# Packing the last MLP chunk of two batches side by side in TensorE's array, with new orders and PSUM banks

**Profiler page.** One profiled execution on the slowest core, in us unless ns is written; L12 is line 12 of the kernel. 1 busy time (PEld: TensorE's weight loads), 2 busy tenths in 40 slices (PEclk: granted clock), 3 DMA queues, 4 the chain that ended last, 5 costly groups with the idle time before them and its releaser, 6 DMA issues.

```text
span 647.0 us, 22112 instructions
## 1 busy us (share of the span) xinstructions
PE 596.0 (92%) x7327; PEld 438.8 (68%) x7328; DVE 532.3 (82%) x1559; ACT 488.3 (75%) x1143; POOL 404.7 (63%) x1100
## 2 busy tenths in 40 slices
PE   6668779999999989999999999999999999999876
PEld 1235557777777766777777777777777777777665
DVE  2565888888999999989789898888999999988631
ACT  1134558788899888979877778787899999988763
POOL 3332455456666777665666665555788899996441
PEclk7756999999999999989999999999999999999999
DMA  8923112122222222212112211312211221000000
GB/s 250 287 74 121 58 30 53 52 69 86 59 59 59 58 59 79 72 59 58 59 59 59 58 59 42 102 40 58 60 57 60 57 60 31 4 13 6 12 29 27
DMA packets 29444, 41.95 MB, mean 65 GB/s; under 512 B 5514, under 2 KB 27146, under 8 KB 29334
## 3 DMA queue, kind: packets, MB, share of 16 engines
q1 hardware_dynamic: 27510, 38.35, 20.1%
q10 hardware_dynamic: 1824, 2.19, 1.1%
HBM read 38.34 MB, written 1.40 MB: 61 GB/s over the span
## 4 chain that ended last, share of the span: by engine, by line
PE 65%; DVE 16%; issue 7%; POOL 6%; DMA 3%; ACT 1%; SPq 1%; DVEq 0%; POOLq 0%; ACTq 0%
PE bank L807 10%; PE bank L738 9%; PE bank L821 8%; PE bank L655 7%; PE bank L698 5%; DVE mx L1328 4%; PE bank L682 4%; PE bank L721 4%; PE bank L668 3%; PE bank L808 3%; DVE qkT L1320 2%; DVE qkT L1313 2%; PE bank L775 2%; PE bank L774 2%; PE bank L751 2%
## 5 line engine op out<-in xcount | busy, mean ns | idle before, releaser
L965 ACT ACTIVATE e<-bank 128x512 f32<-128x512 f32 x256 | 138.5, 597 | 49.6 <-PE bank L721 49.2
L1328 DVE TENSOR_REDUCE mx<-bank 128x4 f32<-128x512 f32 x256 | 167.3, 680 | 8.6 <-PE bank L698 6.4
L821 PE MATMUL bank<-w,gT 128*128 128x144 f32 (+1 forms) x640 | 106.2, 299 | 0.9 <-ACT gT L1017 0.9
L807 PE MATMUL bank<-h2A,wa 128*128 128x256 f32 x320 | 97.0, 395 | 1.6 <-ACT h2A L991 1.6
L1608 POOL TENSOR_TENSOR m<-mx,zeros 128x16 bf16<-128x16 f32 x64 | 16.0, 249 | 123.5 <-DVE mx L1328 123.4
L821 PEld LDWEIGHTS bank<-w,gT 128*128 128x128 f32 (+1 forms) x640 | 85.0, 190 | 8.3 <-ACT gT L1017 1.9
L738 PE MATMUL bank<-e,v 128*32 128x128 f32 x2048 | 84.6, 284 | 1.2 <-DVE mx L1328 0.6
L1593 POOL TENSOR_TENSOR stack<-rem,stack 128x144 bf16<-128x144 f32 x128 | 66.5, 520 | 16.0 <-ACT stack L944 16.0
L738 PEld LDWEIGHTS bank<-e,v 128*32 128x32 f32 x2048 | 49.2, 111 | 28.5 <-issue 21.5
L655 PE MATMUL bank<-wa,hA 128*128 128x432 f32 x128 | 64.2, 585 | 0.5 <-ACT hB L901 0.3
L698 PE MATMUL bank<-qkT 60*128 60x128 bf16 x1024 | 46.8, 221 | 14.4 <-DVE qkT L1313 12.9
(11 more groups left out here) (150 smaller groups left out, 1472.8 us busy)
## 6 DMA issues: line engine op xcount, KB each, us to landing
mod<-mod_scratch SPq DMA_DIRECT2D x60, 432.0 KB, 4.6
wa<-in_wcat SPq DMA_DIRECT2D x4, 576.0 KB, 6.0
qkT<-mT SPq DMA_DIRECT2D x128, 6.0 KB
mod<-in_wcat SPq DMA_DIRECT2D x4, 432.0 KB, 6.5
mod<-mod_scratch ACTq DMA_DIRECT2D x4, 432.0 KB, 5.6
ws_raw<-in_wlast SPq DMA_DIRECT2D x4, 414.6 KB
w<-in_w2cat SPq DMA_DIRECT2D x4, 360.0 KB, 6.7
out_x<-x SPq DMA_DIRECT2D x8, 144.0 KB, 1.9
```

Of the source, the lines that this page charges most:

```text
L807: pe.matmul(dst, wa[:, w, cols], h2A[:, par, :], start=True, stop=False)
L821: mm = pe.matmul(bank[W_BANK][:, u * C:(u + 1) * C], gT[0:k, par, c, u * T:(u + 1) * T], w2[0:k, w, c, :], start=(c == 0), stop=(c == FC - 1))
L965: act.activation(e[:, par, g * GRP:(g + 1) * GRP, :], bank[K_BANK[par][g]][:], ACT.Exp, scale=float(D) ** -0.5).then_inc(e_rdy[g], 1)
L1328: dve.tensor_reduce(mx[:, par, g * GRP:(g + 1) * GRP], bank[S_BANK[par][g]][:].rearrange("p (h k) -> p h k", k=T), AX_X, ALU.max).then_inc ...
```

**Starting point.**

| | before |
|---|---|
| median of 3 executions | 646.15 us (645.62 to 646.55) |
| the profiled execution's own time | 648.77 us |
| its span in the trace | 647.0 us |
| PE busy | 596.0 us, 92% of the span |
| DVE busy | 532.3 us, 82% |
| ACT busy | 488.3 us, 75% |
| POOL busy | 404.7 us, 63% |
| chain that ended last | PE 65%, DVE 16%, issue 7%, POOL 6% |
| mean granted TensorE clock | 0.962 |

**Reference program.**

```python
h = modulate(norm(x), shift_msa, scale_msa)
x = x + gate_msa * attention(h)              # 16 heads of 9 channels; blocks 1 and 3 also norm q and k
h = modulate(norm(x), shift_mlp, scale_mlp)
x = x + gate_mlp * (gelu(h @ W_fc1 + b_fc1) @ W_fc2 + b_fc2)   # 144 -> 576 -> 144
```

**Change tried.** The last chunk of `fc1` becomes four matmuls of 128 columns and 64 output rows: batch 0 of the pair goes to output partitions 0 to 63 and batch 1 to 64 to 127, by `tile_position`. GELU of that chunk covers 128 partitions by 128 columns in place of 64 by 256. In `fc2` each batch has a PSUM bank of its own, the bias enters by a bfloat16 matmul of its own for each batch, from a constant stationary tile, and the last chunk of both batches is two matmuls, one from rows 0 to 63 and one from rows 64 to 127. `gate2` on DVE becomes two operations, one for each bank. The second weight matrix's last chunk is stored twice, once in each half of the partitions. Nearly all PSUM banks are assigned anew, the waits that follow from that are rewritten (two of the new ones are shown), and the order of calls on TensorE, ScalarE, VectorE and GpSimd is changed; `values(b, 0)` and `values(b, 1)` now stand next to each other. TensorE's order is shown whole, VectorE's only at its start.

```diff
 QKV, FC1, PROJ, ADA = 0, 3 * C, 3 * C + FF, 4 * C + FF
-SCOLS = FC1 + FC * P
+B2 = FC1 + FF
+SCOLS = B2 + C
 WCOLS = ADA
...
-HT_BANK = 6, 3
+HT_BANK = 4, 6
 QKV_BANK = 1, 0
-TQ_BANK = 7, 3
-TK_BANK = 6, 4
-MT_BANK = 6, 7
-AV_BANK = 1, 6
+TQ_BANK = 2, 4
+TK_BANK = 7, 6
+MT_BANK = 5, 7
+AV_BANK = 3, 5
 OB_BANK = 4, 7
-OT_BANK = 5, 5
-PJ_BANK = 6, 0
-S_BANK = (3, 7, 4, 6), (5, 7, 3, 4)
-K_BANK = (3, 6, 7, 4), (5, 3, 2, 7)
-T2_BANK, W_BANK = 4, 2
-F_BANK = 2, 5, 2
+OT_BANK = 4, 1
+PJ_BANK = 2, 0
+S_BANK = (2, 3, 4, 6), (6, 3, 7, 4)
+K_BANK = (3, 6, 5, 7), (5, 3, 2, 7)
+W_FIRST = 0
+T2_BANK = 3
+W_BANK = (2, 5)
+F_BANK = 6, 2, 5
 KT_DVE = (0,)
...
                 pe.wait_ge(gate2_rdy, p + 1)
 
-            of_pair = (T2_read, f0_read, f1_read, f2_read, w_read)
+            def wB_read(p):
+                pe.wait_ge(gate2_rdy, p + 1)
+
+            of_pair = (T2_read, f0_read, f1_read, f2_read, w_read, wB_read)
 
...
+            def wB_after(p):
+                after((k2_read, 2 * p + 6), (f2_read, p), (mT_read, 2 * p + 6), (av_read, 2 * p + 5),
+                      (k0_read, 2 * p + 5), (wB_read, p - 1))
...
-                dst = bank[F_BANK[c // 2]][:, (c % 2) * 2 * T:(c % 2 + 1) * 2 * T]
                 cols = slice(FC1 + c * P, FC1 + (c + 1) * P)
-                pe.matmul(dst, wa[:, w, cols], h2A[:, par, :], start=True, stop=False)
-                pe.matmul(dst, ws[:, w, cols], h2B[:, par, :], start=False, stop=True).then_inc(fc1_pe[c], 1)
+                if c < FC - 1:
+                    dst = bank[F_BANK[c // 2]][:, (c % 2) * 2 * T:(c % 2 + 1) * 2 * T]
+                    pe.matmul(dst, wa[:, w, cols], h2A[:, par, :], start=True, stop=False)
+                    pe.matmul(dst, ws[:, w, cols], h2B[:, par, :], start=False, stop=True).then_inc(fc1_pe[c], 1)
+                    return
+                cols = slice(FC1 + c * P, FC1 + FF)
+                for weights, of, first in ((wa, h2A, True), (ws, h2B, False)):
+                    for u in range(2):
+                        mm = pe.matmul(bank[F_BANK[2]][FL * u:FL * (u + 1), 0:T], weights[:, w, cols],
+                                       of[:, par, u * T:(u + 1) * T], start=first, stop=not first,
+                                       tile_position=(0, FL * u))
+                mm.then_inc(fc1_pe[c], 1)
 
             def fc2(p, u, chunks):
 
                 if not is_pair(p):
                     return
                 par, w = p % 2, p // PAIRS % 2
-                if u == 0 and 0 in chunks:
-                    w_after(p)
+                dst = bank[W_BANK[u]][:, 0:C]
+                if 0 in chunks:
+                    (w_after if u == W_FIRST else wB_after)(p)
+                    pe.matmul(dst, busy[0:KS, 0:P], ws[:, w, B2:B2 + C], start=True, stop=False)
+                pe.wait_ge(gelu_rdy[chunks[0] // 2], p + 1)
                 for c in chunks:
-                    if u == 0 and c % 2 == 0:
-                        pe.wait_ge(gelu_rdy[c // 2], p + 1)
-                    k = P if c < FC - 1 else FL + 1
-                    mm = pe.matmul(bank[W_BANK][:, u * C:(u + 1) * C], gT[0:k, par, c, u * T:(u + 1) * T],
-                                   w2[0:k, w, c, :], start=(c == 0), stop=(c == FC - 1))
-                if u == 1 and FC - 1 in chunks:
-                    mm.then_inc(fc2_pe, 1)
+                    pe.matmul(dst, gT[:, par, c, u * T:(u + 1) * T], w2[:, w, c, :], start=False, stop=False)
+
+            def fc2_last(p):
+
+                if not is_pair(p):
+                    return
+                par, w = p % 2, p // PAIRS % 2
+                pe.wait_ge(gelu_rdy[2], p + 1)
+                for u in range(2):
+                    r = slice(FL * u, FL * (u + 1))
+                    mm = pe.matmul(bank[W_BANK[u]][:, 0:C], gT[r, par, FC - 1, 0:T], w2[r, w, FC - 1, :],
+                                   start=False, stop=True)
+                mm.then_inc(fc2_pe, 1)
 
             for t in range(NP + 7):
-                proj(2 * t - 7)
                 key_scores(2 * t - 5, 0)
                 query_scores(2 * t - 4, 1)
                 key_scores(2 * t - 5, 1)
                 qkv_mm(2 * t - 1)
-                values(2 * t - 5, 0)
                 query_scores(2 * t - 4, 0)
                 oT_tr(2 * t - 6)
+                tk(2 * t - 3)
+                values(2 * t - 5, 0)
+                values(2 * t - 5, 1)
                 h2T(t - 5)
-                values(2 * t - 5, 1)
                 tq(2 * t - 3)
+                ob(2 * t - 5)
+                proj(2 * t - 6)
                 fc1(t - 5, 0)
-                ob(2 * t - 5)
+                mT_tr(2 * t - 4)
                 fc1(t - 5, 1)
                 fc1(t - 5, 2)
-                mT_tr(2 * t - 4)
-                tk(2 * t - 3)
                 fc1(t - 5, 3)
+                query_scores(2 * t - 3, 1)
                 fc1(t - 5, 4)
-                proj(2 * t - 6)
-                query_scores(2 * t - 3, 1)
                 query_scores(2 * t - 3, 0)
-                fc2(t - 5, 0, (0, 1, 2))
+                fc2(t - 5, 0, (0, 1))
+                key_scores(2 * t - 4, 1)
+                fc2(t - 5, 0, (2, 3))
                 key_scores(2 * t - 4, 0)
-                fc2(t - 5, 0, (3, 4))
+                fc2(t - 5, 1, (0, 1))
+                hT(2 * t)
+                fc2(t - 5, 1, (2, 3))
                 oT_tr(2 * t - 5)
-                fc2(t - 5, 1, (0, 1, 2))
-                hT(2 * t)
-                key_scores(2 * t - 4, 1)
+                hT(2 * t + 1)
+                mT_tr(2 * t - 3)
+                fc2_last(t - 5)
                 values(2 * t - 4, 0)
-                hT(2 * t + 1)
-                fc2(t - 5, 1, (3, 4))
-                mT_tr(2 * t - 3)
                 values(2 * t - 4, 1)
                 tk(2 * t - 2)
                 tq(2 * t - 2)
                 ob(2 * t - 4)
                 qkv_mm(2 * t)
+                proj(2 * t - 5)
...
-                    m = P if k < 2 else FL
-                    cs = slice(2 * k, min(2 * k + 2, FC))
-                    width = 4 * T if k < 2 else 2 * T
                     if p < 2:
                         act.wait_ge(ada_mod, 4)
                     act.wait_ge(fc1_pe[min(2 * k + 1, FC - 1)], p + 1)
                     ge(act, fc2_pe, p - 1)
-                    act.activation(gT[0:m, p % 2, cs, :], bank[F_BANK[k]][0:m, 0:width],
+                    to = gT[:, p % 2, 2 * k:2 * k + 2, :] if k < 2 else gT[:, p % 2, FC - 1, 0:T]
+                    act.activation(to, bank[F_BANK[k]][:, 0:4 * T if k < 2 else T],
                                    ACT.Gelu_apprx_tanh if p < 2 * PAIRS else ACT.Gelu).then_inc(gelu_rdy[k], 1)
 
...
-            dve.memset(o[:, :, C + 1:2 * P], 0.0)
-            dve.memset(gT[FL:FL + 1, :, FC - 1, :], 1.0).then_inc(set_ones, 1)
+            dve.memset(o[:, :, C + 1:2 * P], 0.0).then_inc(set_ones, 1)
...
-                    dve.tensor_tensor(gated2[:], bank[W_BANK][:, 0:2 * C].rearrange("p (u c) -> p u c", u=2),
-                                      mod2[:, 2 * j:2 * j + 2, GATE:GATE + C], ALU.mult).then_inc(gate2_rdy, 1)
+                    for u in range(2):
+                        i = dve.tensor_tensor(gated2[:, u, :], bank[W_BANK[u]][:, 0:C],
+                                              mod2[:, 2 * j + u, GATE:GATE + C], ALU.mult)
+                    i.then_inc(gate2_rdy, 1)
...
             for t in range(NP + 7):
                 modulate1(2 * t)
                 divided(2 * t - 6)
-                query_stack(2 * t - 4)
+                modulate1(2 * t + 1)
+                gate(2 * t - 7)
+                stats2(2 * t - 8)
                 modulate2(2 * t)
-                gate(2 * t - 7)
-                modulate1(2 * t + 1)
+                maxima(2 * t - 4, 2)
                 maxima(2 * t - 4, 3)
-                stats2(2 * t - 8)
-                maxima(2 * t - 4, 2)
-                first_slots(2 * t - 3)
-                modulate2(2 * t + 1)
...
-        for c in range(FC):
-            m = P if c < FC - 1 else FL
-            w2cat[l, 0:m, c, :] = w[c * P:c * P + m]
-        w2cat[l, FL, FC - 1, :] = f(row[9])
+        for c in range(FC - 1):
+            w2cat[l, :, c, :] = w[c * P:(c + 1) * P]
+        for u in range(2):
+            w2cat[l, u * FL:(u + 1) * FL, FC - 1, :] = w[(FC - 1) * P:FF]
+        b2[l] = f(row[9])
 
     wlast = np.zeros((L, KS, SCOLS), np.float32)
     wlast[:, 0:6 * CR, 0:PROJ] = np.tile(wcat[:, P:C, 0:PROJ], (1, 6, 1))
     wlast[:, 6 * CR:KS, 0:PROJ] = wcat[:, C:C + 1, 0:PROJ]
+    wlast[:, 6 * CR:KS, B2:SCOLS] = b2
...
```

More of the change, by code:

```diff
@@ L496, in hT_after @@
                 if b % 2 == 0:
-                    after((k1_read, b - 4), (pj_read, b - 6), (mT_read, b - 4), (av_read, b - 5),
-                          (s3_read, b - 4), (tk_read, b - 4), (hT_read, b - 2))
-                else:
-                    after((k0_read, b - 5), (s2_read, b - 4), (tq_read, b - 4), (s0_read, b - 5),
```

(221 more changed lines are left out.)

32 lines of the change are left out of this document (13 added, 19 removed).

**Forecast.** TensorE was taken to set the pace mid-kernel, except where VectorE holds it. Packing's 9 to 13 us over 32 pairs, about a third lost where VectorE is full, left about 8 us saved: 638 us, range 627 to 650.

**After the run.** Run time went up by 1.3%.

The changed kernel takes 655.04 us (median of 4, 653.41 to 655.89) where the kernel before takes 646.34 (median of 4, 645.62 to 646.55): a ratio of 1.0134 with a 95% interval of 1.0109 to 1.0159, so **slower by 1.3%**, clear of the noise. The profiled execution took 654.57 us; that of before, 648.77, was the longest of its kernel, so the two profiles show 5.8 of the 8.7 us.

A forecast was written before the change was run, and what follows sets the result against it.

The forecast's parts named there:

- TensorE sets the pace, except where VectorE is full: Mid-kernel, TensorE is busy 98.12 and 93.43 of 100 us, VectorE 94.42 in the latter; less MLP TensorE time shortens steps.
- The packing saves 0.28 to 0.42 us a pair, 9 to 13 us in all: In the MLP on TensorE: savings from both packed last chunks less the bias matmuls, over 32 pairs.
- the last `fc1` chunk: In the MLP: 0.54 us a pair unpacked, 0.27 to 0.34 packed, saving 0.20 to 0.27.
- the last `fc2` chunks: In the MLP: about 0.27 us per batch unpacked, 0.27 to 0.35 for both packed halves, saving 0.20 to 0.27 a pair.
- The two bias matmuls: In fc2 on TensorE: two matmuls of 144 columns give back 0.12 us a pair of the saving.
- The new orders I count as neutral: Across the engines' call orders: no net effect; the largest wait they could remove or enlarge is 12.9 us.
- the largest wait of the kernel before (12.9 us): On TensorE: the scores' wait for the copied transposes, 12.9 us, which the new orders could remove or enlarge.
- About a third of the saving is lost where VectorE is full: Where VectorE is full, about a third is lost and the second gate operation adds to VectorE; about 8 us remain.
- The strongest way to end slower: Orders and banks tie TensorE to VectorE's or ScalarE's reads: 0.5 us over 32 steps less 8 saved; any slower result 0.20.

**Why the prediction was wrong.**

The forecast was 638 us, with 627 to 650 as its range; the kernel took 655.04, slower by 1.3%.

**The main cause.** The new orders and PSUM banks cost about 17 us, twice what the packing saves. With the packing undone and the rest of the change kept (the orders, the banks, the second gate operation), the kernel takes 663.08 us, against 646 before. Of the loss in the changed kernel the largest single part is one wait: TensorE's first query-score call of a step writes a PSUM bank that VectorE's division of an earlier batch must have read, and that division stands behind a modulation. With the two swapped, and nothing else, the kernel takes 647.35 us; with the division one place later, 661.77. Bank, division and modulation stood like that before too, where the call waited instead for VectorE's copy of the transposes behind the division. The new order moved that copy and one operation more ahead of the division, which now ends 4.08 us after VectorE's first read of the MLP's sum in place of 3.19; TensorE's own way to the call grew less (in steps where both engines waited, 3.92 us in place of 3.55 to 3.92). That this is what lengthened the wait is read from the traces; only the place of the division was varied. From the first to the last read of the MLP's sum TensorE's work, counted as how far its matmuls move their modelled end on, is the same before and after (515.4 and 515.2 us), and its idle time grew from 21.0 to 27.6 us, 9.9 us of it before query scores.

**Step by step.**

- *TensorE sets the pace, except where VectorE is full.* Half right. What counted was not VectorE's total work but when it freed a bank: moving one operation of 0.29 us by one place moved the time by 7.7 and 6.7 us (1.1% and 0.8% by the ratios to the kernel before). Nor was it only where VectorE is full: of the waits before query scores 7.6 us lie between 200 and 300 us, where VectorE is 93.58% busy (5.6 before), and 3.7 between 300 and 400 us, where it is 84.73% busy (1.2 before).
- *The packing saves 0.28 to 0.42 us a pair, 9 to 13 us in all.* Right in size: 0.38 us of TensorE's work a step (17.74 to 17.36), and 1.3% of the time (663.08 to 655.04 us), or 1.7% with the division in the better place (659.11 to 647.35). It was made up otherwise than forecast: the last `fc1` chunk gave 0.31 us a pair (0.20 to 0.27 forecast), the last `fc2` chunks 0.10 (0.55 to 0.45; 0.20 to 0.27 forecast), and the bias took back almost nothing. The packed `fc1` chunk takes 0.43 us and not 0.27 to 0.34, which is read as the array's change of shape for it (below); but in the new order the full chunk would pay for a change there too, and takes 0.74. The two bias matmuls, put at 0.12 us, cost next to nothing, since the first matmul behind a score call pays for the change of shape anyway.
- *The new orders I count as neutral.* **This step failed.** It looked at the largest wait of the kernel before (12.9 us) as something that the orders could at most remove or enlarge, and had no term for TensorE's own work. The orders add 0.31 us of work a step (17.43 to 17.74 with the packing undone), which is 9.6 us over 31 steps, and some 7 us of idle time in the same stretch (21.0 to 27.8).
- *About a third of the saving is lost where VectorE is full.* All of it was lost, and in the other blocks too: in the first block, where VectorE is not full, a step went from 17.43 to 17.55 us.
- *The strongest way to end slower: TensorE tied to VectorE's or ScalarE's reads once more in each step, near 654 us.* That is what happened in part, and that the time came out so near is luck: idle time before query scores grew by 9.9 us in place of 16, and added work, which this rival did not have, made up the rest. It was given too small a chance.

**Where the added work comes from.** A score call uses the array as two halves of rows, the values as four groups of columns. Eight score matmuls take 0.33 us behind a call of another shape and 0.225 behind another score call; two full-array transposes take 0.37 us behind scores and 0.22 behind `fc2`; a pair of `fc2` chunks takes 0.69 behind scores and 0.55 otherwise; a full `fc1` chunk takes 0.74 behind scores and 0.54 behind another. So a change of shape costs 0.10 to 0.20 us here. The type of the numbers is not the cause: two float32 transposes take 0.23 us right behind bfloat16 transposes of the same shape. The Trainium skill says in "TensorEngine Tiling (Array Packing)", section "Tiling Modes" (Key Properties), that a change of the tiling mode drains TensorE; the trace agrees that such a change takes time, with the 0.33 against 0.225 us, but no run shows that a drain is what takes it. The new order saves such changes where the values stand together (0.57 + 0.57 us before, 1.01 after) and adds them where `fc1` and `fc2` are cut into more pieces between scores. That these changes make up the 0.31 us is read from the traces, and one run bears their size out for the calls it moved: with the packed `fc1` chunk taken from between two score calls, the two calls took 0.55 in place of 0.66 us, though TensorE's work as a whole fell by only 0.06 us a step. That run was nevertheless slower (659.53 us), because bank reads came later. No run put the whole of TensorE's old order into the new banks, so how the cost not explained by the division (1.9% in the unpacked kernel with the swap) splits between work and waits rests on the traces.

**The clock.** Some of the differences are TensorE's granted clock. From the first to the last read of the MLP's sum it stood at half (1.2 of 2.4 GHz) for 6.8 us before, 10.2 in the changed kernel and 3.4 with the division first. After the start, half-clock stretches begin just behind some of TensorE's longer waits (in the changed kernel behind one of 1.66 us, but not behind those of 2.26 and 2.41) and in the last 50 us, where work runs out. Compared at the same mean clock (0.958; one execution with the swap), the swap is still worth 5 to 6 us. The loss itself is smaller at like clocks: the changed kernel took 653.41 us at 0.963, and three executions of the kernel before took 647.83 to 649.42 at 0.962.

**What to carry to other kernels.**

When a change comes with new orders and buffers, price those as a term of its own, with the sign open; one run with the new order and the old arithmetic separates the two. Where two engines hand banks back and forth, look at which short operation frees the bank that the next call writes, and put it first: total busy time does not show it. Count the changes of array shape on TensorE before cutting a run of like matmuls, and then check what the moved calls' readers will free later.

**What was not expected of the hardware.**

- A wait costs more than its gap: the first score call of a step, directly behind key scores of the same shape, takes 0.23 us when it need not wait (median of the kernel before) and 0.40 when it waited (changed kernel). In one step its weight loads start at 296.41 and its matmuls at 296.44, so both stood behind the wait; what each adds was not tested.
- A bfloat16 matmul of 144 columns put first behind a change of shape is all but free: 0.17 + 0.54 us with it, 0.69 without.
- The two halves of a packed chunk overlap: they start within 0.01 us of each other, and 0.43 us for the packed `fc1` chunk is half of the full chunk's 0.54 and about 0.15 more. That the 0.15 is the change of shape alone is a reading, as no run has this chunk without one.
